# A filling order of its own in front of step 0 of the joint last attention stage

## The diff under test

Steps -4 to -1 are replaced by a list of their own on each engine. TensorE's ten clock-keeping matmul pairs at the start of the stage go; it starts with the keys of batches 0 and 1, then turns the normalised rows of two batches, makes the queries of batch 0, its scores, the queries of batch 1, turns batch 2 and makes the values. VectorE, not GpSimd, normalises the rows of batches 0 to 2. ScalarE copies the first half of batch 1's queries ahead of batch 0's exponentials, and the second between their two groups of four. The three memsets of VectorE move from the start of the stage to the end of the list, behind the square transpose of batch 0's first half. Steps 0 and later have the same order as before.

```diff
--- before.py
+++ after.py
@@ -1322,7 +1322,12 @@
              ("n.D", -4, "dve"), ("w.kv0", 0, "act"), ("w.kv1", 0, "dve"), ("w.kv2", 0, "act"), ("w.kv3", 0, "act"),
              ("n.hT", -1, "act"), ("n.oT", -4, "act"), ("w.hT", 3, "dve"), ("w.q1", 2, "act"), ("n.qk", -1, "act"),
              ("n.v", -3, "act"), ("n.Wo", -4, "dve"), ("n.mT", -2, "dve")]
-    first, last = -4, BATCHES + 3
+    first, last = 0, BATCHES + 3
+    DVE_NORMALISES = 3
+    kv = [(f"w.kv{g}", "dve" if g == 1 else "act") for g in QUARTERS]
+    filled_before = [*((name, -2, engine) for name, engine in kv), ("w.hT", 0, "dve"), ("w.hT", 1, "dve"),
+                     ("w.q0", 0, "act"), ("w.q1", 0, "act"), ("w.q0", 1, "act"), ("w.q1", 1, "act"),
+                     ("w.hT", 2, "dve"), *((name, -1, engine) for name, engine in kv)]
     LAST_WIDE = BATCHES - 1
     turned_by_pe = [(f"w.T{n}", -1, "act") for n in range(4)]
     SQUARE = 32
@@ -1341,9 +1346,9 @@
     def values_made(b):
         return (b + 1) // 2 * 2 - 1
 
-    ring = Fills((name, t + lag, engine) for t in range(first, last + 1)
-                 for name, lag, engine in (turned_by_pe if t == LAST_WIDE + 1 else []) + order
-                 if (makes_keys_values(t) if name.startswith("w.kv") else 0 <= t + lag < BATCHES))
+    ring = Fills(filled_before + [(name, t + lag, engine) for t in range(first, last + 1)
+                                  for name, lag, engine in (turned_by_pe if t == LAST_WIDE + 1 else []) + order
+                                  if (makes_keys_values(t) if name.startswith("w.kv") else 0 <= t + lag < BATCHES)])
     chunks = INNER // 128
     half_rows = 64
     GROUP = 4
@@ -1461,7 +1466,6 @@
 
         @block.tensor
         def _(pe):
-            keep_clock(nc, scores[:, 0, 0, 0, :], ident, START_COUNT)
             for semaphore, value in waits:
                 pe.wait_ge(semaphore, value)
 
@@ -1671,6 +1675,17 @@
                 filled_by(nc.tensor.matmul(start_fill("n.Wo", b)[:, 0:DIM], n_oT[:, :], N.wo[:, :],
                                            start=True, stop=True), "n.Wo")
 
+            w_keys(-2)
+            for b in range(2):
+                w_transpose_h(b)
+            for n in range(2):
+                w_queries(0, n)
+            for s in range(2):
+                w_score(0, s)
+            for n in range(2):
+                w_queries(1, n)
+            w_transpose_h(2)
+            w_values(-1)
             for t in range(first, last + 1):
                 if t == LAST_WIDE + 1:
                     w_transpose_probs(t - 1, 0)
@@ -1773,6 +1788,15 @@
                 copied("n.v", b, n_v[:, b % 2, :, :, 0:NARROW],
                        bank("n.v", b)[:, 0:DIM].rearrange("p (c e d) -> p c e d", e=2, d=NARROW))
 
+            w_keys_values(-2, (0, 2, 3))
+            w_queries(0, 0)
+            w_queries(0, 1)
+            w_queries(1, 0)
+            w_exponentiate_0(0, 0)
+            w_queries(1, 1)
+            w_exponentiate_0(0, 1)
+            w_keys_values(-1, (0, 2, 3))
+            w_exponentiate_1(0)
             for t in range(first, last + 1):
                 if t == LAST_WIDE + 1:
                     for n in range(4):
@@ -1815,10 +1839,6 @@
         def _(dve):
             for semaphore, value in waits:
                 dve.wait_ge(semaphore, value)
-            nc.vector.memset(n_maxima[:, :, :, :, :], 0.0).then_inc(cleared, 1)
-            nc.vector.memset(n_v[:, :, :, :, :], 0.0).then_inc(cleared, 1)
-            dve.wait_ge(cleared, 2)
-            nc.vector.memset(n_v[:, :, :, :, NARROW:NARROW + 1], 1.0).then_inc(cleared, 1)
 
             def slot_scores(s):
                 return scores[:, s, :, :, :].rearrange("p r i k -> p (r i) k")
@@ -1832,6 +1852,14 @@
                 nc.vector.memset(wait_carrier[:, :], 0.0)
                 nc.vector.bn_aggr(moments[:, p, :], stats[:, p, :]).then_inc(moments_ready, 1)
 
+            def w_normalise(b):
+                dve.wait_ge(moments_ready, b + 1)
+                dve.wait_ge(rstd_ready, b + 1)
+                if b >= 1:
+                    await_filled(dve, "w.hT", b - 1)
+                nc.vector.tensor_scalar(w_rows_h[:, :], x[:, b, :], moments[:, b % 2, 0:1], rstd[:, b % 2, :],
+                                        ALU.subtract, ALU.mult).then_inc(w_rows_h_ready, 1)
+
             def w_row_maxima(b, s):
                 dve.wait_ge(w_scores_full[s], b + 1)
                 nc.vector.tensor_reduce(w_row_max[:, s, :], slot_scores(s), AX.X, ALU.max).then_inc(w_max_ready[s], 1)
@@ -1914,6 +1942,28 @@
                 nc.vector.tensor_tensor(x[:, b, :], bank("n.Wo", b)[:, 0:DIM], n_x_bias[:, b % 2, :],
                                         ALU.add).then_inc(emptied["dve"], 1)
 
+            w_statistics(0)
+            w_statistics(1)
+            w_normalise(0)
+            w_keys_values(-2, 1)
+            w_turned_h(0)
+            w_normalise(1)
+            w_statistics(2)
+            w_turned_h(1)
+            w_row_maxima(0, 0)
+            w_negate_maxima(0)
+            w_row_maxima(0, 1)
+            w_subtract_maxima(0)
+            w_normalise(2)
+            w_turned_h(2)
+            w_invert(0, 0)
+            w_statistics(3)
+            w_keys_values(-1, 1)
+            w_turn_squares(0, 0)
+            nc.vector.memset(n_maxima[:, :, :, :, :], 0.0).then_inc(cleared, 1)
+            nc.vector.memset(n_v[:, :, :, :, :], 0.0).then_inc(cleared, 1)
+            dve.wait_ge(cleared, 2)
+            nc.vector.memset(n_v[:, :, :, :, NARROW:NARROW + 1], 1.0).then_inc(cleared, 1)
             for t in range(first, last + 1):
                 if real(t + 1):
                     w_row_maxima(t + 1, 0)
@@ -1959,6 +2009,8 @@
             def w_inverse_deviation(b):
                 p = b % 2
                 pool.wait_ge(moments_ready, b + 1)
+                if b >= 2:
+                    pool.wait_ge(w_rows_h_ready, b - 1)
                 nc.gpsimd.tensor_tensor(var_eps[:, p, :], moments[:, p, 1:2], eps[:, :], ALU.add).then_inc(var_ready, 1)
                 pool.wait_ge(var_ready, b + 1)
                 nc.gpsimd.tensor_tensor(rstd[:, p, :], var_eps[:, p, :], minus_half[:, :],
@@ -2003,11 +2055,15 @@
                                                    half_mask[:, n:n + 1], no_bias[:, :], ALU.mult, ALU.add)
                 done.then_inc(n_parts_ready, 1)
 
+            for b in range(DVE_NORMALISES):
+                w_inverse_deviation(b)
             nc.gpsimd.memset(no_bias[:, :], 0.0).then_inc(masks_ready, 1)
             for n in range(2):
                 nc.gpsimd.tensor_tensor(half_mask[:, n:n + 1], quad_mask[:, 2 * n:2 * n + 1],
                                         quad_mask[:, 2 * n + 1:2 * n + 2], ALU.add).then_inc(masks_ready, 1)
             pool.wait_ge(masks_ready, 3)
+            w_divide(0, 0)
+            w_inverse_deviation(3)
             for t in range(first, last + 1):
                 if real(t - 2):
                     n_set_parts(t - 2)
@@ -2046,6 +2102,8 @@
                                  w_relay[h].rearrange("(i b) j h a -> j b i h a", b=SQUARE)[j]
                                  ).then_inc(w_probsT_landed[b % 2][h], 16)
 
+            away(0, 0)
+            back(0, 0)
             for t in range(first, last + 2):
                 if real(t - 5):
                     await_emptied(sp, "n.Wo", t - 5)
```

## What the kernel has to compute

```python
# L2: x (32,128,128), context (32,128,96)
h = layernorm(x, gamma, beta)
Q = (h @ Wq).reshape(B, NQ, 16, 64)
K = (context @ Wk).reshape(B, NC, 16, 64)
V = (context @ Wv).reshape(B, NC, 16, 64)
attn = softmax(einsum('bihd,bjhd->bhij', Q, K), axis=-1) * 64 ** -0.5
x = x + einsum('bhij,bjhd->bihd', attn, V).reshape(B, NQ, 1024) @ Wo + bo
# L3: the same form with 16 heads of 8 and no layernorm
x = x + einsum('bld,ed->ble', attention(x @ Wq.T, context @ Wk.T, context @ Wv.T), Wo) + bo
```

## The kernel as it stood

| | us |
|---|---|
| median of three runs | 1671.55 (1671.17 to 1672.45) |
| the profiled execution's own time | 1667.4 |
| its span in the profile | 1665.6 |
| start of the stage in the span | 1104.2 |
| TensorE busy | 1599.6 (96%) |
| VectorE busy | 1201.9 (72%) |
| ScalarE busy | 1046.6 (63%) |
| GpSimd busy | 756.7 (45%) |

### One profiled run, no edit

How to read it: one execution, slowest core, us unless ns; L and a number is a source line. 1 busy time by engine, 2 the same in 40 slices (tenths; PEclk the granted TensorE clock), 3 DMA queues, 4 the chain that set the end, 5 groups by cost and what they waited for, 6 DMA issues and landing times. The chain is left out here.

```text
span 1665.6 us, 49749 instructions
## 1 busy us (share of the span) xinstructions
PE 1599.6 (96%) x18240; PEld 1365.4 (82%) x18240; DVE 1201.9 (72%) x2395; ACT 1046.6 (63%) x3075; POOL 756.7 (45%) x1126
## 2 busy tenths in 40 slices
PE   7999999999999999989999998978999999999997
PEld 6888888878888888868978887867898898898986
DVE  5777777777777777746757775646887787888872
ACT  4777777777777777743336665435666666666663
POOL 3444444454444444422314442644555554555541
PEclk9999999999999999999999999998999999999997
DMA  7777667788677767740040000004545446444430
GB/s 198 197 196 188 184 184 200 201 210 217 185 187 192 188 185 192 190 140 9 0 115 2 3 3 2 1 1 127 154 137 166 145 136 178 124 141 146 135 117 9
DMA packets 229002, 220.07 MB, mean 132 GB/s; under 512 B 20610, under 2 KB 225092, under 8 KB 228740
## 3 DMA queue, kind: packets, MB, share of 16 engines
q1 hardware_dynamic: 228836, 217.79, 47.5%
HBM read 116.01 MB, written 101.71 MB: 131 GB/s over the span
## 5 line engine op out<-in xcount | busy, mean ns | idle before, releaser
L952 POOL TENSOR_TENSOR L_probs<-L_probs,L_inv_sum 128x1024 f32<-128x1024 f32 x128 | 242.8, 1897 | 88.3 <-DVE L_inv_sum L848 88.3
L736 ACT ACTIVATE L_probs<-L_scores,L_neg_max 128x128 f32<-128x128 f32 x512 | 182.7, 386 | 134.6 <-DVE L_neg_max L828 134.6
L822 DVE TENSOR_REDUCE L_row_max<-L_scores 128x8 f32<-128x1024 f32 x128 | 156.2, 1220 | 42.5 <-PE L_scores L594 42.5
L854 DVE STREAM_TRANSPOSE L_squares<-L_probs 128x1024 f32<-128x1024 f32 x125 | 153.0, 1224 | 0.3 <-POOL L_probs L952 0.3
L1983 POOL TENSOR_TENSOR L2L_w_probs<-L2L_w_probs,L2L_w_inv_sum 128x1024 f32<-128x1024 f32 x64 | 121.4, 1896 | 62.0 <-DVE L2L_w_inv_sum L1863 60.4
L1999 POOL TENSOR_SCALAR L2L_n_k_apart<-L2L_n_qk,quad_mask 128x128 f32<-128x128 f32 x128 | 55.5, 448 | 186.1 <-ACT L2L_n_qk L1724 175.8
L1735 ACT ACTIVATE L2L_w_probs<-L2L_scores,L2L_w_neg_max 128x128 f32<-128x128 f32 x256 | 91.2, 385 | 74.3 <-DVE L2L_w_neg_max L1843 74.3
L594 PE MATMUL L_scores<-L_kT,L_qT 64*128 64x128 f32 x2048 | 131.8, 278 | 0.9 <-ACT L_kT L725 0.9
L645 PE MATMUL L_ring<-L_probsT,L_v 128*64 128x128 f32 x2048 | 126.6, 276 | 4.7 <-issue 3.8
L645 PEld LDWEIGHTS L_ring<-L_probsT,L_v 128*64 128x64 f32 x2048 | 110.5, 137 | 24.7 <-issue 21.8
L594 PEld LDWEIGHTS L_scores<-L_kT,L_qT 64*128 64x128 f32 x2048 | 119.4, 188 | 12.5 <-ACT L_oT L725 8.1
(11 more groups left out here) (239 smaller groups left out, 4491.7 us busy)
## 6 DMA issues: line engine op xcount, KB each, us to landing
L_relay<-L_squares SPq DMA_DIRECT2D x125, 512.0 KB, 3.4
L_probsT<-L_relay SPq DMA_DIRECT2D x500, 128.0 KB, 3.7
L2L_relay<-L2L_w_squares SPq DMA_DIRECT2D x62, 512.0 KB, 3.6
L2L_w_probsT<-L2L_relay SPq DMA_DIRECT2D x248, 128.0 KB, 2.9
ctx_blocks<-ctx_turned SPq DMA_DIRECT2D x48, 128.0 KB, 3.5
out_x<-x SPq DMA_DIRECT2D x32, 64.0 KB, 2.8
ctx_turned<-ctxT SPq DMA_DIRECT2D x1, 1536.0 KB, 7.1
L0a_wq<-in_L_xattn_Wq SPq DMA_DIRECT2D x2, 256.0 KB, 3.1
```

The source lines that it names most:

```text
L736: done = nc.scalar.activation(slot_probs(at, 0)[:, n, :], scores[:, 0, r, i, :], ACT.Exp, scale=layer_of(at).scale, bias=neg_max[:, n:n + ...
L822: nc.vector.tensor_reduce(row_max[:, s, :], slot(s), AX.X, ALU.max).then_inc(max_ready[s], 1)
L854: nc.vector.transpose(squares[:, at.n % 2, :, SLOT_HEADS * s:SLOT_HEADS * (s + 1), :] .rearrange("p j h a -> p h j a"), slot_probs(at, s). ...
L952: nc.gpsimd.tensor_tensor(to, to, inv_sum[:, :, s, :].unsqueeze(3) .to_broadcast([TOKENS, 2, GROUP, TOKENS]), ALU.mult).then_inc(divided, 1)
```

## Forecast, written ahead of the run

TensorE, busy 214.13 of 220 us, sets the pace from about 1180 us, unchanged; the filling's serial chain shifts everything behind. Step 0 7.2 us earlier, minus 1.5 for slow keys, leaves 5.7: 1666.0 us, 8 times in 10 between 1663.0 and 1669.3.

## Timing with the edit

Run time stayed within half a per cent, down by 0.47%.

| | before | changed |
|---|---|---|
| median, us | 1668.24 (9 runs, 1663.95 to 1672.45) | 1660.53 (9 runs, 1657.38 to 1663.55) |
| ratio, 95% interval | | 0.9953 (0.9935 to 0.997) |
| the profiled execution's own time, us | 1667.4 | 1663.55 |
| its span, us | 1665.6 | 1661.8 |
| end of the stage before, us | 1103.91 | 1106.77 |

The ratio is 7.8 us of 1668, with an interval of 5.0 to 10.8. The kernel before came out at 1671.55 in its first three runs and at 1668.24 over nine. In the two profiled executions the stages ahead of the change, which it doesn't touch, took 2.86 us longer in the changed kernel, so the spans differ by less than the stage itself. From here on positions are counted from the end of the stage before: the end of its last addition on VectorE, at the time in the table's last row.

What follows compares the result with a forecast made beforehand.

Steps and rivals of the forecast that it cites:

- First maximum 6.5 us earlier: End of the filling: keys start at once, in about 2.87 us, so batch 0's first row maximum starts near 1112.6, 6.5 us earlier.
- Step 0 starts 7.2 us earlier: From batch 0's first maximum to step 0's takes 11.7 us instead of 12.4, so step 0 starts 7.2 us earlier.
- the way through exponentials, division and transpose, 11.7 us: First maximum to step 0's: maximum 1.5, wait 1.3, exponentials with copy 3.7, reciprocal and division 2.2, transpose 1.3, memsets 1.7.
- The shift is kept by everything behind it: Behind the filling: what the serial chain loses or gains should shift everything behind it.
- "Minus 1.5 us" for step 0's keys at the low clock: Step 0: TensorE idles some 6 us ahead of the keys, which then take 4.36 for 2.87, minus 1.5 us.
- The strongest way to the other side, low clock through the filling and the first steps: TensorE could stay at about 0.66, eating the gain and ending near 1675 us; slower by over 0.2% had chance 0.05.

## Looking back

### Why the prediction was right in direction and missed its range

The change moves the keys of the first two batches to the very front of the stage and gives the four filling steps an order of their own. Measured: 1660.53 us, 0.47% below the kernel before (0.30 to 0.65%), or 7.8 us. The prediction said 1666.0, in 1663.0 to 1669.3, that is 5.7 us less than 1671.55.

Positions here are those of one profiled execution of each kernel, counted from the end of the stage before. The markers are VectorE's first row maximum over the scores of a batch: batch 0's ends the filling, batch 1's begins step 0, batch 2's begins step 1.

**The main cause.** The stage starts as one serial chain, and the gain is that this chain is shorter, above all because the keys run beside statistics and normalising instead of behind them. Step 1 begins 8.16 us earlier. With the keys put back behind the first queries, 4.46 of these were lost; with the keys first as the only change to the old kernel, 4.36 were gained, and both shifts were still there at the last batch. Some of this is the clock and not the overlap: in the old kernel the keys took 4.36 us at the low clock, first in the stage they took 2.87. The ten clock-keeping matmul pairs in front take 2.47 us, and once the keys lead the chain, these lie on it: put back, they delayed batch 0's maximum by 2.28 us and step 1's by 1.35. The times of whole runs bear out a gain for each of these kernels over the old one (0.9974 with the keys put back, 0.9964 with the keys first alone, 0.9953 changed), but don't part them: from the last batch's maximum to the kernel's last addition the same code took 57.5 to 64.9 us.

**First maximum 6.5 us earlier: right.** It came 6.74 us earlier, with the keys at 2.9 us and at full clock.

**Step 0 starts 7.2 us earlier: right in number, with a path left out.** It was 7.55. The prediction took the way through exponentials, division and transpose, 11.7 us, and left the values out; in the trace the values at the low clock (2.93 us) and VectorE's copy of them ended last, ahead of the transpose, and the way took 11.55. That the number held is in part luck: the division had ended only 0.3 us before. With the clock pairs put back the values ran in 1.58 us, and the way went as predicted and took 11.37.

**The shift is kept by everything behind it: right up to the last batch.** Batches 2 to 31 kept 7.6 to 8.4 us. The last 60 us gave 1.3 back in the profiled pair, at a lower granted clock in unchanged code.

**"Minus 1.5 us" for step 0's keys at the low clock: the step that failed.** The idle time ahead of them was 5.16 us and they were slow, even more than said (5.50 for 2.87 us, 2.6 longer). But from step 0's first maximum to step 1's it took 13.53 us where it had been 14.14: the term was a gain of 0.6. Two things stand behind that. First, in the old kernel the quick keys weren't what the queries waited for. Its chain of waits runs through division, transpose and VectorE's key copy:

```profile
1137.95 1.91 POOL L2L_w_probs L1983
...
1139.88 1.25 DVE L2L_w_squares L1869
1141.12 0.58 DVE L2L_w_kT L1882
...
1141.75 1.82 PE L2L_ring L1546 x8
1143.58 2.03 PE L2L_scores L1494 x16
```

So of 2.6 us of slower keys only about 1.1 shows: from the negation of step 0's maximum to the queries it is 8.99 us before and 10.10 changed. Second, the last two rows were at the low clock (1.82 and 2.03 us), and in the changed kernel they are not (queries 1.07 us in the timeline, the first 16 score matmuls 1.12 in the chain of waits):

```profile
1138.13 1.07 PE L1550 MATMUL L2L_ring<-L2L_w_hT,L_wq 128*128 128x128 f32 x8
...
1139.20 1.12 PE L2L_scores L1498 x16
```

The slow stretch had moved to a place where most of it was covered, and that gives back 1.7. With 18 clock-keeping pairs in the idle time the keys took 2.87 us again, the queries started 1.3 us earlier, and then queries and scores were slow: 0.4 us were lost instead of 2.6 gained. The kernels with quick keys needed 14.0 to 14.1 us for this step, all with slow keys 12.5 to 13.5. The Trainium skill, in "TensorE: Matmul & The Clock Gate", section "A second HAM failure mode: psum-queue depth-cycling", tells of a bf16 kernel in which frequent short idle times between groups of matmuls made the clock swing between its two levels. This fp32 trace fits it, with the low level back behind 1.36 us without work right after quick keys, but no run here varies that idle time alone.

**The sum and the range.** With the measured terms it is 7.55 + 0.6 = 8.2 us instead of 5.7. The larger part of the 5.5 us between the forecast and the result, 3.3 us, is not the change's: the prediction started from three runs at 1671.55, and the kernel before had 1668.24 over nine. From there its own 5.7 us would have given 1662.5, still above the result but 2 us from it. With the right gain of 8.2 but the old starting figure the forecast would have been 1663.4, inside the stated range, and the result would still have been below that range. A range whose lower end lay 8.5 us under the starting figure left no room for a starting figure that moves by 3.

**The strongest way to the other side, low clock through the filling and the first steps:** it did not come. Without the clock-keeping pairs the granted clock (third from the end; the old kernel first) was 1.00 up to batch 0's maximum, against 0.89:

```profile
1103.91:1119.14 15.23, 10.63 (x106) 9.32 (x108) 4.29 (x15) 4.25 (x7) 4.98 (x12) 0.89 0.01 2
...
1106.77:1115.26 8.49, 6.43 (x86) 5.78 (x88) 3.33 (x15) 4.25 (x7) 2.62 (x9) 1.00 0.01 2
```

In the two stretches behind it, up to step 0 and up to step 1, it was 0.85 and 0.75 where it had been 0.74 and 0.87, and in the next 30 us 1.00 in both. TensorE went from the stage before into the keys with 0.94 us between them. With the keys put back behind the queries it had 2.98 us without work behind the stage before, and the queries that followed were slow (3.16 us; 1.79 in the changed kernel). That the idle time is the reason is not shown, as they were slow in two variants with the keys in front too.

**What the parts are worth.** Three parts of the change are small or negative at step 1: memsets moved back to the front made it 1.2 us earlier still, and taking back VectorE's normalising and the order of the copies together cost 0.68 us. These figures and those of keys and pairs don't add up to 8.16, as parts cover each other and each figure holds whatever the low clock hit in that execution, up to 1.6 us. Whether memsets in front are quicker for the whole kernel was not settled: 1657.29 us in six runs against 1660.53, with ratios to the kernel before that are the same (0.9953).

### What to carry to other kernels

In the filling of a pipeline, start first what depends on nothing and is long, and ask of every instruction in front of it whether it now leads the chain: here 2.9 us of keys moved to the front brought over half the gain at step 1, and the warm-up matmuls that had been free behind a memset would have cost 2.3 us there, and 1.35 two batches later. Don't book a slower operation at its full extra length before looking at which path ends second; and when a stretch at low clock moves, count what becomes quick as well as what becomes slow. Anchor a prediction of half a per cent on the spread of the runs, not on three of them.

### What the runs showed of the hardware

TensorE's same instructions in the same order met the low clock at different places from one variant to the next: the 16 query matmuls of the filling took 1.79 us in the changed kernel, and 2.62 and 3.20 us in two variants in which they began only 0.3 and 0.5 us later behind the same keys (GpSimd normalising, memsets in front). The Trainium skill, in "TensorE: Matmul & The Clock Gate", section "Part 1: The HAM clock gate", says that the number of slow matmuls changes from run to run of one kernel, with the phase of the clock's control at the start. That fits, though here it was seen between variants and not between executions of one. Single positions of one profiled execution thus carry about 1.5 us in the filling, an estimate from these query groups (1.41 us more in the one, 1.58 with the scores in the other). The end of the kernel carries more: from the last batch's first maximum to the last addition, the same code took 57.5 us in the quickest of eight executions and 64.9 in the slowest. And 18 pairs of warm-up matmuls (4.18 us) held the clock through keys of 2.87 us, and not past 1.36 us of idle time behind them, where the queries took 2.08 us instead of 1.07.
